# A conditioned layer and a recurrence on one core: another beginning and another last store

**Profile.** One profiled execution on the slowest core, in us unless ns is written; L12 is line 12 of the kernel. 1 busy time (PEld: TensorE's weight loads), 2 busy tenths in 40 slices (PEclk: granted clock), 3 DMA queues, 4 the chain that ended last, 5 costly groups with the idle time before them and its releaser, 6 DMA issues.

```text
span 1172.2 us, 65584 instructions
## 1 busy us (share of the span) xinstructions
PE 1141.8 (97%) x28912; PEld 898.5 (77%) x28912; DVE 728.3 (62%) x2827; ACT 504.1 (43%) x1549; POOL 769.4 (66%) x636
## 2 busy tenths in 40 slices
PE   5889999999999999999999999999999999999997
PEld 1268888888888888888888888888888888888875
DVE  5556666666666666666666666666666666665543
ACT  1354444443444444444444444444444445444431
POOL 0576767766676776677776676777667777667631
PEclk9899999999999999999999999999999999999999
DMA  9412222222222222222222222222222222211111
GB/s 191 72 32 56 73 68 64 60 68 52 70 66 66 59 73 54 62 69 68 58 70 61 59 71 66 66 57 71 57 62 67 69 59 71 57 33 37 40 39 48
DMA packets 148900, 74.58 MB, mean 64 GB/s; under 512 B 15876, under 2 KB 147080, under 8 KB 148616
## 3 DMA queue, kind: packets, MB, share of 16 engines
q1 hardware_dynamic: 148040, 69.34, 24.8%
q10 hardware_dynamic: 576, 1.05, 0.4%
HBM read 36.77 MB, written 33.55 MB: 60 GB/s over the span
## 4 chain that ended last, share of the span: by engine, by line
PE 92%; DVE 2%; POOL 2%; ACT 1%; issue 1%; DMA 1%; SPq 1%; POOLq 0%; DVEq 0%
PE z L766 37%; PE xw_ps L690 28%; PE y_ps L690 27%; DMA bias_r<-in_L_cond_b_dram 1%; POOL xs L373 0%; SPq L248 0%; POOL x_t L362 0%; DVE h_t L548 0%; POOL wx_lo L356 0%; DVE xmax L445 0%; ACT h_r L292 0%; ACT x_hi L306 0%; POOL o_t L383 0%; ACT x_s L308 0%; POOL xs_lo L378 0%
## 5 line engine op out<-in xcount | busy, mean ns | idle before, releaser
L766 PE MATMUL z<-wh_sb,h_t 128*32 128x128 f32 x16384 | 555.0, 273 | 5.4 <-DVE h_t L548 4.2
L766 PEld LDWEIGHTS z<-wh_sb,h_t 128*32 128x32 f32 x16384 | 493.9, 110 | 78.7 <-issue 14.0
L548 DVE STREAM_TRANSPOSE h_t<-h_r 128x64 f32<-128x64 f32 x1024 | 190.1, 224 | 413.3 <-ACT h_r L292 413.3
L292 ACT ACTIVATE h_r<-z 128x64 f32<-128x64 f32 x1024 | 172.8, 220 | 558.3 <-PE z L766 554.6
L366 POOL TENSOR_TENSOR x_lo<-x_s,x_hi 128x512 f16<-128x512 f32 x124 | 144.4, 1164 | 179.4 <-ACT x_s L308 179.4
L383 POOL TENSOR_TENSOR o_t<-h_t,x_t 128x512 f32<-128x512 f32 x128 | 164.0, 1281 | 109.2 <-DVE h_t L548 89.8
L690 PE MATMUL y_ps<-xs_hi,w_hi 128*32 128x512 f16 x2176 | 224.9, 379 | 0.0
L690 PE MATMUL xw_ps<-x_hi,wx_hi 128*32 128x512 f16 x1984 | 211.6, 379 | 0.0
L690 PE MATMUL xw_ps<-x_lo,wx_hi 128*32 128x512 f16 x1984 | 211.6, 379 | 0.0
L690 PE MATMUL xw_ps<-x_hi,wx_lo 128*32 128x512 f16 x1984 | 211.6, 379 | 0.0
L690 PE MATMUL y_ps<-xs_lo,w_hi 128*32 128x512 f16 x1984 | 211.2, 379 | 0.0
(11 more groups left out here) (80 smaller groups left out, 873.4 us busy)
## 6 DMA issues: line engine op xcount, KB each, us to landing
out_dram<-o_r SPq DMA_DIRECT2D x512, 64.0 KB, 1.8
x_in<-in_x_dram SPq DMA_DIRECT2D x448, 64.0 KB, 2.3
x_in<-in_x_dram SPq DMA_DIRECT2D x16, 256.0 KB, 10.1
w_sb<-in_L_cond_weight_dram ACTq DMA_DIRECT2D x4, 256.0 KB, 4.7
wx_sb<-in_L_cond_Wx_dram SPq DMA_DIRECT2D x4, 256.0 KB, 9.0
wh_sb<-in_L_cond_Wh_dram SPq DMA_DIRECT2D x4, 256.0 KB, 9.2
cond_r<-in_cond_dram SPq DMA_DIRECT2D x4, 16.0 KB, 3.9
bias_r<-in_L_cond_b_dram SPq DMA_DIRECT2D x1, 2.0 KB
```

The lines of the kernel that those rows point to most:

```text
L292: nc.scalar.activation(h_r[:, t % 2, at:at + PW], z[t % 2][:, at:at + PW], ACT.Tanh).then_inc(h_done, 1)
L548: nc.vector.transpose(h_t[:, t, PC * part:PC * part + PC].rearrange("p c b -> p (c b)"), h_r[:, t % 2, PW * part:PW * part + PW]).then_inc ...
L766: mm = nc.tensor.matmul(z[t % 2][G * j:G * j + G, 0:128], h_t[:, (t - 1) % STEPS, k], wh_sb[:, k, 128 * j:128 * j + 128], start=False, sto ...
```

**Starting point.**

| what | value |
|---|---|
| time, median of 3 | 1173.82 us (1173.81 to 1174.43) |
| profiled execution: time / span | 1174.22 / 1172.2 us |
| busy PE, POOL, DVE, ACT | 97%, 66%, 62%, 43% of the span |
| W0 landed, first use (ScalarE squares) | 8.43 us |
| x of window 0 landed, first transpose | 14.27 us |
| first y matmul; last first-window y matmul | 17.54; 34.3 us |
| one float32 (c, k) part, 4 matmuls of 512 columns: until 23.5 us; from then to 45 us | 0.86; 0.43 us |
| largest of one block of x or one weight, VectorE | 2.27 us |
| add or multiply of 128x512: VectorE; GpSimd | 0.69; 1.28 us |
| low half of 128x512 on GpSimd | 1.16 us |
| transposes of one window's x, VectorE | 2.49 us |
| store of 64 KB, issue to landing | 1.8 us |

**Reference program.**

```python
def _L0_cond_ref(Efou, y, weight):          # Efou = x [32,512,512], y = cond [32,512]
    ys = y * scale
    d = jax.lax.rsqrt(jnp.einsum('bi,io->bo', ys * ys, weight * weight) + EPS)
    return jnp.einsum('bsi,io->bso', Efou * ys[:, None, :], weight) * d[:, None, :]
def _L1_cond_ref(x, h0, Wx, Wh, b):
    xw = jnp.einsum('ntd,dh->nth', x, Wx) + b
    def step(prev_h, xw_t):
        next_h = jnp.tanh(xw_t + prev_h @ Wh)
        return (next_h, next_h)
    _, hs = jax.lax.scan(step, h0, jnp.swapaxes(xw, 0, 1))
    return jnp.swapaxes(hs, 0, 1)
x = x + _L0_cond_ref(x, cond_1024, L0_cond_weight)
x = x + _L1_cond_ref(x, cond_1024, L1_cond_Wx, L1_cond_Wh, L1_cond_b)
```

**Patch.** The x of window 0 comes in two transfers of eight steps from one queue, cond and W0 from another; x of window 1, Wx, Wh and further x wait for earlier transfers. TensorE runs 48 matmuls on zeros first, and then the first y in two halves of eight steps. The addition that gives window 0's x1 moves from VectorE to GpSimd, the low half of W0 from GpSimd to VectorE. The scale of Wx no longer comes with that of W0 but later, and half of Wx is split ahead of window 0. Of the last four steps two are added on GpSimd and the last two on VectorE one by one; three are stored ahead of the last from two queues, the last one by a single transfer.

```diff
-            for j in range(NJ):
-                sp.dma_start(cond_r[G * j:G * j + G, :], cond_rows[j]).then_inc(cond_in, DMA)
-            load(0)
+            for half in range(2):
+                at = HALF * half
+                for j in range(NJ):
+                    sp.dma_start(x_in[G * j:G * j + G, 0, at:at + HALF],
+                                 x_rows[j][:, at:at + HALF, :]).then_inc(x_half[half], DMA)
...
+            act.dma_start(cond_r[:, :], cond_rows).then_inc(cond_in, DMA)
+            for j in range(NJ):
+                act.dma_start(w0_sb[G * j:G * j + G], weight_rows(w0)[j]).then_inc(w0_in, DMA)
...
+            for k in range(2):
+                high_w(2, wx_sb, wx_hi, k, wx_hi_done)
+                scaled_wx(k)
             for n in range(NB):
                 window(n)
+            act.wait_ge(o_turned, NQ * NB)
+            j = NJ - 1
+            act.dma_start(out_rows[j][:, SEQ - QT:SEQ - 1, :],
+                          o_r[G * j:G * j + G, NQ - 1, 0:QT - 1]).then_inc(o_stored[NQ - 1], DMA)
+            act.wait_ge(o_last_step, 3)
+            act.dma_start(out_rows[:, :, SEQ - 1], o_r[:, NQ - 1, QT - 1]).then_inc(o_stored[NQ - 1], DMA)
...
-            for k in range(NC):
-                w_low(w0_hi, w0_lo, k, w0_hi_done, w0_lo_done)
+            for c in range(NC):
+                sum_x1(0, c)
             scale_x(1, 0)
             scale_x(1, 1)
...
+            w_low(wx_hi, wx_lo, 0, wx_hi_done, wx_lo_done)
+            w_low(wx_hi, wx_lo, 1, wx_hi_done, wx_lo_done)
...
+            max_block(1)
+            scale_y(0, 0)
...
+            for k in range(NC):
+                low_w0(k)
             dve.wait_ge(bias_in, DMA)
             nc.vector.transpose(bias_t[:, :, :].rearrange("p c b -> p (c b)"), bias_r[:, :]).then_inc(bias_done, 1)
...
             dem_scale(1)
+            top_wx()
+            top_turn(2, 3, wxtop_step, 1)
+            top_groups(2, 3, wxtop_step, 2)
+            turn_xwb(0, 0)
+            w_held(2, 3, wxtop_step, 2)
+            w_power(2, 3, wxtop_step, 4)
+            w_up(2, 3, wxtop_step, 5)
+            turn_xwb(0, 1)
             xw_down_of(1)
+            turn_xwb(0, 2)
+            turn_xwb(0, 3)
+            seed(0, 0)
+            max_block(2)
             top_fold(2)
...
-            turn_out(NB - 1, NQ - 1)
+            sum_step(NB - 1, STEPS - 1, o_last[:, :])
+            dve.wait_ge(o_last_step, 2)
+            nc.vector.transpose(o_r[:, NQ - 1, QT - 1], o_last[:, :]).then_inc(o_last_step, 1)
...
+            pe.wait_ge(warm_clear, 1)
+            pe.wait_ge(tops_clear, 3)
+            for _ in range(12):
+                for j in range(NJ):
+                    nc.tensor.matmul(xw_ps[0][G * j:G * j + G, :], warm[:, 0:G], warm[:, :], start=True, stop=True)
...
             top_sum(1)
-            for _ in xw_chunks(0):
+            first_xw = xw_chunks(0)
+            for _ in range(12):
+                next(first_xw)
+            pe.wait_ge(xheld_done, 1)
+            w_sum(2, 3, wxtop_step, 3)
+            for _ in first_xw:
                 pass
```

More of the change, by code:

```diff
@@ L19 @@
 NQ = STEPS // QT
+HALF = STEPS // 2
 PARTS = 2
@@ L168, in build @@
         xs0_done = sem("xs0_done")
+        x_half = [sem(f"x_half{i}") for i in range(2)]
         xs_scaled = sem("xs_scaled")
@@ L264, in _, with high_w, scaled_wx @@
                 store(n, 2)
-            store(NB - 1, NQ - 1)
-            for q in range(NQ):
+            sp.wait_ge(o_turned, NQ * NB)
+            for j in range(NJ - 1):
+                sp.dma_start(out_rows[j][:, SEQ - QT:SEQ - 1, :],
+                             o_r[G * j:G * j + G, NQ - 1, 0:QT - 1]).then_inc(o_stored[NQ - 1], DMA)
+            for q in range(NQ - 1):
                 sp.wait_ge(o_stored[q], NJ * DMA * NB)
+            sp.wait_ge(o_stored[NQ - 1], NJ * DMA * NB + DMA)
         @block.scalar
         def _(act):
+            act.dma_start(cond_r[:, :], cond_rows).then_inc(cond_in, DMA)
+            for j in range(NJ):
+                act.dma_start(w0_sb[G * j:G * j + G], weight_rows(w0)[j]).then_inc(w0_in, DMA)
             act.wait_ge(probe_clear, 1)
             nc.scalar.activation(table_probe[:, 0:1], table_probe[:, 0:1], ACT.Sqrt).then_inc(probe_rooted, 1)
-            for j in range(NJ):
-                act.dma_start(w0_sb[G * j:G * j + G], weight_rows(w0)[j]).then_inc(w0_in, DMA)
-            def split_w(w, w_sb, w_hi, k, hi_done, scaled_before):
+            def high_w(w, w_sb, w_hi, k, hi_done):
                 if k == 0:
-                    act.wait_ge(w_up_done, 1)
+                    act.wait_ge(w_up_done, 1 if w == 0 else 2)
                 nc.scalar.activation(w_hi[:, k], w_sb[:, k], ACT.Copy, scale=wup[:, w:w + 1]).then_inc(hi_done, 1)
[L281 to L287, removed]
+            def scaled_wx(k):
+                if k == 0:
+                    act.wait_ge(dem_summed, 1)
+                nc.scalar.activation(w0_sq[:, k], wx_sb[:, k], ACT.Copy, scale=wup[:, 2:3]).then_inc(wx_hi_done, 1)
             def tanh(n, t):
@@ L325, in window @@
                     tanh(n, t)
-                    if n == 0 and t in (0, 2, 4, 6):
-                        split_w(1, wx_sb, wx_hi, t // 2, wx_hi_done, 0)
                     if live(nxt) and t in (1, 3, 5, 7):
                         x1_high(nxt, t // 2)
+                    if n == 0 and t in (2, 4):
+                        high_w(2, wx_sb, wx_hi, t // 2 + 1, wx_hi_done)
+                        scaled_wx(t // 2 + 1)
                     if live(ahead) and t in (10, 11, 12, 13):
@@ L342, in _ @@
             for k in range(NC):
-                split_w(0, w0_sb, w0_hi, k, w0_hi_done, 0)
-            for c in range(NC):
-                xs_high(1, c)
+                high_w(0, w0_sb, w0_hi, k, w0_hi_done)
             act.wait_ge(bias_done, 1)
-            for c in range(NC):
-                add_bias(0, c)
+            xs_high(1, 0)
+            xs_high(1, 1)
+            add_bias(0, 0)
+            add_bias(0, 1)
+            xs_high(1, 2)
+            add_bias(0, 2)
+            xs_high(1, 3)
+            add_bias(0, 3)
+            for k in range(2):
+                high_w(2, wx_sb, wx_hi, k, wx_hi_done)
+                scaled_wx(k)
             for n in range(NB):
                 window(n)
+            act.wait_ge(o_turned, NQ * NB)
+            j = NJ - 1
+            act.dma_start(out_rows[j][:, SEQ - QT:SEQ - 1, :],
+                          o_r[G * j:G * j + G, NQ - 1, 0:QT - 1]).then_inc(o_stored[NQ - 1], DMA)
+            act.wait_ge(o_last_step, 3)
+            act.dma_start(out_rows[:, :, SEQ - 1], o_r[:, NQ - 1, QT - 1]).then_inc(o_stored[NQ - 1], DMA)
         @block.gpsimd
         def _(pool):
+            nc.gpsimd.memset(warm[:, :], 0.0).then_inc(warm_clear, 1)
             def w_low(w_hi, w_lo, k, hi_done, lo_done):
                 pool.wait_ge(hi_done, 2 * k + 2)
-                nc.gpsimd.tensor_tensor(w_lo[:, k], w_s[:, k % 2], w_hi[:, k], ALU.subtract).then_inc(lo_done, 1)
+                nc.gpsimd.tensor_tensor(w_lo[:, k], w0_sq[:, k], w_hi[:, k], ALU.subtract).then_inc(lo_done, 1)
             def sum_x1(m, c):
@@ L397, in window @@
                         x1_low(nxt, c)
-                    if c == 1:
-                        sum_out(n, 0)
+                    if n == 0 and c in (1, 2):
+                        w_low(wx_hi, wx_lo, c + 1, wx_hi_done, wx_lo_done)
+                sum_out(n, 0)
                 sum_out(n, 1)
@@ L427, in turn_x @@
             def turn_x(m, q):
-                if q == 0:
+                if m == 0:
+                    if q % 2 == 0:
+                        dve.wait_ge(x_half[q // 2], NJ * DMA)
+                elif q == 0:
                     wait_loaded(dve, m)
@@ L439, in max_step, with max_steps @@
                 nc.vector.tensor_reduce(xmax[:, t:t + 1], x_in[:, m % NX, t, :], AXIS.X, ALU.max,
+                                        apply_absolute_value=True).then_inc(x_maxed, 1)
+            def max_steps(m, t):
+                if t == 0:
+                    wait_loaded(dve, m)
+                    dve.wait_ge(xtop_folded, m - 1)
+                nc.vector.tensor_reduce(xmax[:, t:t + 2], x_in[:, m % NX, t:t + 2, :], AXIS.X, ALU.max,
                                         apply_absolute_value=True).then_inc(x_maxed, 1)
@@ L533, in seed, with sum_step, turn_last @@
                 nc.vector.tensor_copy(z[t % 2][:, 0:128], xwb[:, n % 2, t]).then_inc(z_seeded, 1)
+            def sum_step(m, t, o):
+                dve.wait_ge(h_turned, PARTS * (STEPS * m + t + 2))
+                dve.wait_ge(x1_done, NC * m + NC)
+                nc.vector.tensor_tensor(o.rearrange("p (c b) -> p c b", c=NC), h_t[:, t], x1_t[:, m % 2, :, t, :],
+                                        ALU.add).then_inc(o_last_step, 1)
+            def turn_last(m):
+                dve.wait_ge(o_turned, NQ * m + 2)
+                sum_step(m, STEPS - 2, o_t[:, 1, (QT - 2) * 128:(QT - 1) * 128])
```

(184 more changed lines are left out.)

100 lines of the change are left out of this document (33 added, 67 removed).

**Outcome.** Change in run time: -1.3%.

The changed kernel takes 1157.04 us (median of 4 runs, 1156.53 to 1157.98), the kernel before 1173.82 us beside it. The ratio is 0.9867 with a 95% interval of 0.9854 to 0.9880: faster, by 16.8 us. The profiled execution's span is 1156.0 us instead of 1172.2 us, 16.2 us less.

A forecast was written before the change was run, and what follows sets the result against it. TensorE was taken never to wait from 83.64 us on, so only the first step, window 0 and the end could move: 15.5 + 5.5 + 3 = 24 us gained, so 1150 us, range 1144 to 1156 us.

The forecast's parts named there:

- the first step near 42 us: Beginning: VectorE's list to about 35 us, then 7 us on TensorE, start the first recurrence product near 42 us, 15.5 us gained.
- The norm and the scales: Beginning, on VectorE: with W0 at 11 us and the second half of x at 12 us, both done by about 20.5 us.
- The eight parts: Beginning of the kernel before, on TensorE: eight parts took 6.40 us between 45 and 58 us, at a clock of 0.74.
- The four low halves of W0: Beginning, in VectorE's list: splitting off the low half of W0 takes 2.8 us.
- The long wait of TensorE for the sum of Wx's largest: Beginning: TensorE waits at about 35 us for this sum, and its clock may halve again.
- the last stretch: Beginning, on TensorE after that wait: the last four parts and the first 16-bit chunk, allowed 7 us.
- Window 0: First nine steps, to 83.64 us: 6.5 us lost to splitting Wx; half moves ahead, 1 us stays, 5.5 us gained.
- The end: After the last step: smaller addition and transpose save 1.4 us, fewer stores about 1.6 us of issue, 3 us together.
- The way to the other side: Beginning: x1 on GpSimd and VectorE's longer list keep TensorE's clock halved; first step 62 us, about 1175.5 us; slower: 0.03.

**Why the prediction was wrong.**

The prediction said 1150 us, range 1144 to 1156 us, and the kernel took 1157.04 us. The direction was right, the gain of 24 us was too large: 15.5 us for an earlier first step (the first recurrence product), 5.5 us in window 0 (the first 16 steps) and 3 us at the end, where the traces show 10.0, 3.8 and 2.5 us.

**The main cause of the outcome** is that TensorE reaches the first recurrence product 10.0 us sooner (47.40 instead of 57.43 us), and the largest piece of that is the order of ScalarE's list, a part of the change that the cut diff leaves out. Before, the additions of the bias to window 0's xw stood behind four roundings of window 1's x that wait for GpSimd; TensorE stood 3.31 us for the bank, the accumulator of xw's first chunk, that the first addition frees, and its granted clock was then 0.55 over the next 6.2 us. The changed kernel does the first two additions behind two of the roundings. With that order put back alone into the changed kernel the first step came at 54.39 us, 7.0 us later, and the time was 1163.85 us. The prediction did not name this wait for the bank: it had the transfers and VectorE's list set the first step. Next come the splitting of Wx (all of it put back into window 0: loss there 4.3 instead of 0.5 us, 1161.71 us), the first y begun on half of x (made to wait for all of it: first step 2.7 us later, 1161.32 us) and the end (put back: 1160.05 us).

**The step that failed: the first step near 42 us.** It was reckoned as VectorE's list up to 35 us and 7 us on TensorE behind it. The list reached that point at 41.2 us, and TensorE then took 6.1 us. VectorE in the changed kernel:

```profile
16.66 0.29 DVE L736 TENSOR_SCALAR dem_s<-sum_ps 128x128 f32<-128x128 f32 x1 [2.32 <-PE sum_ps L942]
23.27 2.28 DVE L501 TENSOR_REDUCE xmax<-x_in 128x16 f32<-128x2048 f32 x1
30.00 0.69 DVE L570 TENSOR_TENSOR yd<-xw_ps,dem 128x512 f32<-128x512 f32 x1 [1.60 <-POOL x_t L400]
33.35 4.79 DVE L722 SCALAR_TENSOR_TENSOR w_lo<-w_sb,wup,w_hi 128x512 f16<-128x512 f32 x4
41.01 0.19 DVE L704 TENSOR_REDUCE wtop<-wtop_r 128x1 bf16<-128x32 f32 x1
```

The errors, in order:

- The norm and the scales were put at 20.5 us; VectorE had them at 23.27 us. W0, put at 11 us, let the first y begin at 11.94 us. VectorE then waited 2.32 us for the sum behind the norm (16.66 us), which TensorE delivered late: the sum stood behind four half parts of y, which took 3.4 us at a granted clock of 0.50. The rate of TensorE's float32 products had been misread: the table ahead of the prediction gives 0.86 and 0.43 us for a part of four matmuls of 512 columns, but a float32 matmul is two rows of the trace, and what had been read off was half a part. A part takes 0.87 us at the full clock (the twelve parts from 29.79 us on fill 10.5 us) and about 1.7 us at the lower one (these four half parts, 3.4 us). The eight parts that the prediction counted in 6.40 us of the kernel before were four. A 16-bit pass with as many columns takes a quarter of a part, 2.6 us for twelve, 0.22 us each. The Trainium skill, FP8 and Floating Point Precision, TensorE Precision Notes, says that true FP32 takes four passes through the array; the trace agrees, with 0.87 against 0.22 us.
- For the same reason VectorE's fourth scaling (`yd`) waited for the end of y until 30.0 us; its row names GpSimd, but with half of the second half of y left out it began at 28.8 us.
- The four low halves of W0 on VectorE were priced at 2.8 us and took 4.79 us, as GpSimd worked beside them; with GpSimd held back they took 2.73 us. The Trainium skill, SBUF — State Buffer, Who interferes with whom, says that a VectorE operation with two inputs in SBUF contends with a GpSimd operation that reads SBUF, and calls the port pair that they share an exclusive lock; the trace agrees in that side by side they lasted 4.8 us, and 2.7 and 2.5 us apart.
- The long wait of TensorE for the sum of Wx's largest, with a halved clock behind it, did not come: it waited 1.07 us, the clock stayed at 1.00, and the last stretch took 6.1 instead of 7 us. The longer float32 parts had filled the time.

Together: 2.8 us late at the scales, 3.4 us in VectorE's list behind them (17.9 instead of 14.5 us), less 0.9 us in the last stretch, which is the 5.4 us between 42 and 47.4 us to within the rounding.

**Window 0** was right in its mechanism and wrong in its size. The prediction took the product at 83.64 us of the kernel before for the ninth behind the first one; the trace has it as the tenth. The slip is in a division: the 1050.2 us up to the product at 1133.85 us are 484 steps of 2.17 us, and 485 were counted. So the loss before was 4.3 and not 6.5 us, and of 5.5 us forecast 3.8 us came. The loss left over was 0.5 us, less than the 1 us allowed. That two quarters of Wx ahead of the window take the loss away is shown: with all four back in it, it was 4.3 us again.

**The end** was right in its mechanism and near in its size: 3 us forecast, 2.5 us in the trace, and 2.6 us of span when it alone was put back. The shorter addition and transpose gave the 1.4 us forecast; fewer stores behind them gave 1.1 and not 1.6 us.

**The way to the other side**, x1 on GpSimd holding TensorE at a halved clock through the beginning, did not come about. The additions on GpSimd took 1.28 us each and held VectorE up for 0.68 us in the first such wait, but TensorE had its own float32 products to do meanwhile and stayed at the full clock from 15.3 us on (0.98 to 1.00 in the stretches up to 47.4 us).

What the 48 matmuls on zeros bring that TensorE runs at the very start was not tried. They ended at 6.15 us, the first y began 5.8 us later, and the clock in its first 3.4 us was 0.50 all the same. Nor is it settled how much of the 4.3 us by the medians, against 2.7 us in the profiled runs, came from making y wait for all of x; the landing of the transfers moves from run to run (the first half of x at 8.97 us in the changed kernel, at 10.62 us with GpSimd held back).

**What to carry to other kernels.**

Before a beginning is priced by the list of one engine, find where the bounding engine stands still and what frees it: a wait of 3.3 us behind another engine's list was followed here by a lower clock that cost 3 us more, and moving the first two additions forward in ScalarE's list was worth more (7.0 us of the first step) than any other part that was taken back alone. Count steps by their rows in the trace where it shows them, rather than back from a far one, and check what one row of a matmul stands for against a group whose number of instructions the program gives. After the longest list is cut, the next one is often close: here VectorE, GpSimd and TensorE came to the first step within about a microsecond of each other, and of two runs that each took about 1 us off one of them neither showed a lower time.

**What the runs showed of the hardware that was not expected.**

- The same VectorE operation (128x512, two inputs in SBUF) took 0.68 us on the mean with GpSimd idle and 1.2 us with GpSimd scaling beside it (2.73 and 4.79 us for four), and GpSimd's own operations were longer too (1.69 instead of 1.28 us). A VectorE operation of 128x128 took 0.24 us with GpSimd idle and 1.29 us beside it.
- TensorE's granted clock was 0.60 in the 3.6 us behind a wait of 2.7 us, and 0.54 in the 6.7 us behind one of 3.8 us; behind a wait of 1.07 us it was 1.00. So work taken off TensorE in a stretch where it then waits can be given back at once: eight half parts left out, 3.5 us, brought the first step only 0.8 us forward, and the twelve parts behind that wait took 12.0 instead of 10.5 us.
